# Attention's prologue: order and queues of the first loads, the maxima's rows and the weight pieces

**Profile.** How to read it: one execution, slowest core, us unless ns; L and a number is a source line. 1 busy time by engine, 2 the same in 40 slices (tenths; PEclk the granted TensorE clock), 3 DMA queues, 4 the chain that set the end, 5 groups by cost and what they waited for, 6 DMA issues and landing times. The chain is left out here.

```text
span 2339.8 us, 31553 instructions; the slowest of 8 cores (2320.4 to 2339.8 us)
## 1 busy us (share of the span) xinstructions
PE 1990.4 (85%) x10917; PEld 1204.9 (51%) x11010; DVE 1556.4 (67%) x3292; ACT 1014.0 (43%) x1550; POOL 806.9 (34%) x892
## 2 busy tenths in 40 slices
PE   6898748999999999997756999999758999538868
PEld 5788621222222222222636989888747777412246
DVE  5887637999999999992662444444337775436633
ACT  3454514777777777775531222222122231106720
POOL 3457864232221111100352333333335542156210
PEclk9999956999999999998867999999969999658979
DMA  4024552122211211202532010100040000243110
GB/s 122 1 77 120 174 141 75 47 69 66 76 40 42 66 33 37 58 3 64 163 141 73 21 42 22 42 21 28 14 125 24 27 19 10 76 122 101 48 48 9
DMA packets 116722, 145.47 MB, mean 62 GB/s; under 512 B 22516, under 2 KB 91380, under 8 KB 115926
## 3 DMA queue, kind: packets, MB, share of 16 engines
q1 hardware_dynamic: 92982, 106.66, 15.3%
q0 software_dynamic: 23584, 36.80, 5.6%
HBM read 94.02 MB, written 49.03 MB: 61 GB/s over the span
## 5 line engine op out<-in xcount | busy, mean ns | idle before, releaser
L1211 DVE TENSOR_REDUCE f_fa_pm<-f_fa_ring 128x1 f32<-128x512 f32 x1152 | 732.1, 683 | 78.5 <-PE f_fa_ring L1290 69.0
L1181 ACT ACTIVATE f_fa_probs<-f_fa_score 128x1024 f32<-128x1024 f32 (+1 forms) x640 | 566.0, 937 | 329.6 <-PE f_fa_score L1310 328.9
L1290 PE MATMUL f_fa_ring<-f_fa_ks,f_fa_qs 64*128 64x512 bf16 x1152 | 276.3, 406 | 61.6 <-DMA f_fa_qs<-ffn_qk 55.0
L1310 PE MATMUL f_fa_score<-f_fa_qs,f_fa_ks 98*128 98x512 bf16 (+1 forms) x1059 | 301.8, 390 | 30.0 <-DMA f_fa_qs<-f_fa_neg 14.4
L1323 PE MATMUL f_fa_acc<-f_fa_probs,f_fa_va 128*32 128x512 f32 (+1 forms) x2560 | 320.8, 574 | 3.2 <-ACT f_fa_probs L1181 1.0
L1290 PEld LDWEIGHTS f_fa_ring<-f_fa_ks,f_fa_qs 64*128 64x128 bf16 x1152 | 66.6, 93 | 395.9 <-DVE f_fa_pm L1211 277.1
L1124 POOL COPY f_fa_va<-f_fa_values 128x256 f32<-128x256 f32 x40 | 15.8, 395 | 507.3 <-PE f_fa_acc L1323 482.3
L1310 PEld LDWEIGHTS f_fa_score<-f_fa_qs,f_fa_ks 98*128 98x128 bf16 (+1 forms) x1152 | 90.7, 98 | 177.4 <-issue 78.5
L1863 POOL TENSOR_TENSOR fe_hl<-fe_v,fe_hh 128x384 fp32r<-128x384 f32 x88 | 88.9, 1017 | 103.0 <-ACT fe_hh L1902 102.8
L1944 DVE SCALAR_TENSOR_TENSOR fe_acc<-fe_ex,fe_row,fe_acc 128x256 f32<-128x256 f32 x132 | 63.9, 484 | 86.7 <-PE fe_ex L2019 83.3
L2709 POOL TENSOR_TENSOR ra_prod<-ra_q 128x1024 f32<-128x1024 f32 x32 | 72.8, 2277 | 101.4 <-ACT ra_q L2750 100.9
(11 more groups left out here) (448 smaller groups left out, 4444.9 us busy)
## 6 DMA issues: line engine op xcount, KB each, us to landing
ffn_qk<-fr_parts SPq DMA_DIRECT2D x96, 128.0 KB, 2.3
f_fa_ks<-ffn_qk SPq DMA_DIRECT2D x80, 128.0 KB
f_fa_raw<-w POOLq DMA_DIRECT2D x20, 512.0 KB, 5.9
fe_row<-sorted_rows SPq DMA_DIRECT2D x11, 780.0 KB, 4.5
f_fa_qs<-ffn_qk SPq DMA_DIRECT2D x128, 64.0 KB
f_fa_ks<-ffn_qk POOLq DMA_DIRECT2D x160, 32.0 KB, 2.9
f_fa_values<-ffn_values SPq DMA_DIRECT2D x5, 1024.0 KB, 12.6
fr_x<-x SPq DMA_DIRECT2D x8, 512.0 KB, 9.7
```

The costliest lines, as they stand in the source:

```text
L1181: nc.scalar.activation(probs[(2 * k + h) % 4][:, :], score[h][:, :], ACT.Exp, scale=SCALE).then_inc(exp_done, 1)
L1211: nc.vector.tensor_reduce(pm[:, j % 2, j // 4, j // 2 % 2:j // 2 % 2 + 1], bank(x)[:, :], AX.X, ALU.max).then_inc(ring_read, 1)
L1290: nc.tensor.matmul(bank(x)[:, :], qs[u % NB][rows, h, p * P:(p + 1) * P], ks[u % NB][rows, h, half * G:(half + 1) * G], start=True, stop=T ...
L1310: mm = nc.tensor.matmul(score[h][:, q:q + G], ks[u % NB][rows, h, k * P:(k + 1) * P], qs[u % NB][rows, h, q:q + G], start=True, stop=True)
```

**Starting point.**

- time, median of 3 (lowest to highest): 2344.46 us (2335.55 to 2508.96)
- the profiled execution's own time: 2341.56 us
- its span, slowest core (all cores): 2339.8 us (2320.4 to 2339.8)
- busy: PE, DVE, ACT, POOL: 85%, 67%, 43%, 34%
- first attention: entry, first matmul, first matmul of the second pass: 317.02, 335.14, 367.83 us
- second attention: the same: 2067.60, 2081.57, 2105.41 us
- granted clock from 317 to 368 us: 0.50

**Reference program.**

```python
q = apply_rope((src @ Wq) heads); k = apply_rope((src @ Wk_c @ Wk) heads); v = (src @ Wv_c @ Wv) heads   # 16 heads of 16
attn = softmax(einsum('bhqd,bhkd->bhqk', q, k) / sqrt(16), axis=-1)
sa = einsum('bhqk,bhkd->bhqd', attn, v) @ Wo
x = rmsnorm(src + sa, norm1_w)        # shared and routed experts follow
```

**Change tried.** Unit 0's two key loads stay with SyncE and its four query loads are issued by ScalarE. The identity goes behind the keys. Behind it come the values of sequence 0, unit 1's loads and the four DMAs of unit 0's maxima; the other sequence's values (first call only) and the loads of units 2 to 4 follow. On GpSimd the fills and value copies of units 2 to 4 come without their loads; then it waits until the maxima's rows of unit 0 are in, issues the remaining rows of units 2 to 4, and then weight pieces 0 and 1. TensorE waits for the identity only ahead of the first transposition of maxima.

```diff
@@ -1037,22 +1037,29 @@
         def bank(x):
             return ring[place[x] % 3]
 
+        def load_keys(eng, u):
+            for h in range(2):
+                two = qk_d[1, 2 * u + h, 0:2].rearrange("(o b) d t -> o (b d) t", o=1)
+                eng.dma_start(ks[u % NB][MAIN[h]:MAIN[h] + 64, h], two.broadcast_to([2, 2 * DH, T])).then_inc(loaded[u % NB], 16)
+
+        def load_queries(eng, u):
+            for h in range(2):
+                for part in range(2):
+                    eng.dma_start(qs[u % NB][MAIN[h] + 32 * part:MAIN[h] + 32 * part + 32, h],
+                                  qk_d[0, 2 * u + h, part:part + 1, :, 0:query_tokens].broadcast_to([2, DH, query_tokens])
+                                  ).then_inc(loaded[u % NB], 16)
+
         @block.sync
         def _(sp):
-            sp.dma_start(ident[:, :], w["ident"]).then_inc(ident_in, 16)
-
             def load(u):
 
+                if u == 0:
+                    load_keys(sp, 0)
+                    return
                 if u >= NB:
                     sp.wait_ge(score_made, (u - NB + 1) * 2 * KT)
-                q, k, at = qs[u % NB], ks[u % NB], u % NB
-                for h in range(2):
-                    of_q, of_k = qk_d[0, 2 * u + h, :, :, 0:query_tokens], qk_d[1, 2 * u + h]
-                    sp.dma_start(k[MAIN[h]:MAIN[h] + 64, h], of_k[0:2].rearrange("(o b) d t -> o (b d) t", o=1).broadcast_to([2, 2 * DH, T])
-                                 ).then_inc(loaded[at], 16)
-                    for part in range(2):
-                        sp.dma_start(q[MAIN[h] + 32 * part:MAIN[h] + 32 * part + 32, h],
-                                     of_q[part:part + 1].broadcast_to([2, DH, query_tokens])).then_inc(loaded[at], 16)
+                load_keys(sp, u)
+                load_queries(sp, u)
 
             def load_values(b):
                 if b >= NV:
@@ -1077,12 +1084,13 @@
                              V[:, b % NV, 0:QT, :]).then_inc(heads_out, 16)
 
             load(0)
-            for b in range(NV):
+            sp.dma_start(ident[:, :], w["ident"]).then_inc(ident_in, 16)
+            load_values(0)
+            load(1)
+            max_rows(0)
+            for b in range(1, NV):
                 load_values(b)
-            for u in range(1, 3):
-                load(u)
-            max_rows(0)
-            for u in range(3, NB):
+            for u in range(2, NB):
                 load(u)
             for u in range(units):
                 if u + 1 < units:
@@ -1143,13 +1151,16 @@
             pool.wait_ge(va_ready, 1)
             set_rows(1)
             load_rest(1)
-            load_piece(0)
-            load_piece(1)
             values(1)
             for i in range(2, NB):
                 set_rows(i)
+                values(i)
+
+            pool.wait_ge(rows_in[0], 64)
+            for i in range(2, NB):
                 load_rest(i)
-                values(i)
+            load_piece(0)
+            load_piece(1)
 
             def split_piece(n):
 
@@ -1188,6 +1199,7 @@
                     act.wait_ge(ring_made, place["result", u - 1] + 1)
                 nc.scalar.copy(osb[:, :], acc[:, :]).then_inc(osb_ready, 1)
 
+            load_queries(act, 0)
             for u in range(units):
                 for k in range(KT):
                     exps(u, k)
@@ -1270,8 +1282,6 @@
 
         @block.tensor
         def _(pe):
-            pe.wait_ge(ident_in, 16)
-
             def free(x):
 
                 if place[x] >= 3:
@@ -1292,6 +1302,8 @@
 
             def turn_maxima(u):
                 x = ("maxima", u)
+                if u == 0:
+                    pe.wait_ge(ident_in, 16)
                 pe.wait_ge(mx_ready, u + 1)
                 free(x)
                 nc.tensor.transpose(bank(x)[0:2 * QT, 0:P], mx[:, :], ident[:, :]).then_inc(ring_made, 1)
```

**Estimate beforehand.** It took the change to act on the starts of the two attentions, stretches of about 50 and 38 us. 21 us gained and about 24 us lost gave no change: 2343 us, range 2332 to 2354.

**After the run.** Change in run time: +0.6%.

The changed kernel takes 2356.85 us (median of 35 runs) against 2352.32 us (35 runs). Disturbed runs, which blur both medians, are left out of the ratio: 1.006, 95% interval 1.0045 to 1.0074, or some 14 us slower.

A forecast was written before the change was run, and what follows sets the result against it.

The forecast's parts named there:

- 21 us of gains: Starts of both attentions: unit 0's loads 6 and 4 us sooner, plus 11 us less waiting for maxima's rows.
- the weight pieces' wait: ScalarE at piece 0, which lands some 17 us after the rows: stalls about 10 us, second attention 14, returning all gain.
- the earlier rows: Unit 0's second pass: waits of 4.16 and 8.50 us for the maxima's rows mostly go, 11 us gained.
- the strongest way to slower: Values 1, delayed loads and pieces collide, load 2 late, clock longer at half, both attentions: about 25 us, 2368 us.
- 6 and 4 us from unit 0's loads: Attention starts: one value load behind the queries instead of two, and six loads side by side, save 6 and 4 us.
- the 30.55 us of idle time: First attention's start: TensorE's 30.55 us wait, read as waiting for unit 0's queries.
- the step's copy: ScalarE's copy: about 3 us earlier than before in the first attention, 6 us later in the second.
- The later clock: The clock, at half through the prologue, may rise later too; no size of its own.

**Why the prediction was wrong.**

It said no change, 2343 us, as 21 us of gains would be given back by the weight pieces' wait. The kernel became 0.6% slower, some 14 us, beyond noise.

**The main cause.** SyncE issues its DMAs in order. The four small DMAs of unit 0's maxima had stood ahead of the loads of units 3 and 4 already; the change puts them ahead of the second sequence's values and unit 2's loads too, and holds these back until the maxima exist, 38.6 us after the attention's entry. In the 12 us before, and the 5 in which the rows are on their way, the DMA engines are 0.12 and 0.03 busy; with SyncE's order of before they were 0.21 and 0.16. The loads drain slowly, so they are still in the queue when unit 1's maxima are ready, and unit 1's second pass waits 10.62 us for its rows. With the weight pieces put back alone that wait grew to 13.39 us, in the second attention from 1.76 to 15.63 us, and the kernel stayed at 1.0066 of the time before. With SyncE's order put back too, no wait over 3 us was left there in the first attention, 6.78 us were left in the second (7.77 before the change), and the ratio was 0.9977 (each ratio is to the kernel before on the same chip). So with the pieces early the new order by itself costs 0.0089, some 21 us: the gain of unit 0 is paid back, and more, at unit 1. With the pieces late, putting SyncE's order back takes the ratio from 1.006 to 1.0018 only, some 10 us, as the stall at the pieces stays. In the second attention there is no second sequence, so there unit 2's loads are the only ones newly held back, and they are enough for the longer wait. With part of the loads moved later still, the wait passed on to unit 2 (14.61 us) and the kernel took 1.0167 of the time before.

**The step that failed: the earlier rows were counted as 11 us of gain.** The two waits at unit 0's second pass did go (4.16 and 8.50 us before, under 1 us after), and it started 4.8 and 8.0 us earlier. But they went at the cost of the loads behind, and I did not ask what stands in front of the next unit's rows. I had this only as the strongest way to slower, as a late load of unit 2; it was unit 1's rows, in the same queue. And part of the gain did not need the new order: with SyncE's order of before and only the weight pieces late, the first attention's wait for unit 0's rows was gone as well, and 3.4 to 4.1 us of the second's were left.

**The second step that failed: 6 and 4 us from unit 0's loads.** Measured: nothing. The first matmul came 17.56 us after the entry instead of 18.11, and in the second attention 14.46 instead of 13.97. (Of the 30.55 us of idle time that I read as the wait for the queries, only these 18.11 lie behind the entry.) I took the two value loads of 1 MB for the competitor. In the changed kernel one of them is gone from there, and in the last 4.5 us of the wait the DMA engines are only 0.13 busy at 48 GB/s, two engines' worth of sixteen; the matmul comes no earlier. Each load writes two copies with the copies as outermost dimension, and a second queue did not raise that share. With each copy as a transfer of its own, the first matmul came after 10.41 us, the wait at unit 1 of the first attention was gone, and the kernel took 0.993 of the time before, although the order and the late pieces stayed. So the slow loads are also why holding them back costs so much.

The Trainium skill, page "DMA: Bandwidth & Descriptors", section "Rules for kernel authors", says that an outermost dimension smaller than 16, such as a leading broadcast of that many copies, confines the whole DMA to at most that many engines; the trace agrees, with 0.13 and 0.14 of sixteen while such loads, or the rows sent behind them, are awaited. The same section says that spreading DMAs over several issuing engines brings no bandwidth, only issue time; the trace agrees, with 17.56 us against 18.11.

**The pieces: the mechanism was right, its share of the loss was not.** I expected ScalarE to stall some 10 and 14 us for piece 0; it stalled 9.10 and 17.43 us. (That the step's copy would come 3 us earlier than before and 6 us later does not follow from my own terms, which give about no change and 2 to 3 us later; it came 4.5 and 9.5 us later.) With SyncE's order of before, the late pieces alone take the ratio from 0.9977 to 1.0018, some 10 us (the intervals touch: 0.9946 to 1.0008 and 0.9994 to 1.0041), and the attentions' lengths show it more plainly: the first gets 6.1 us longer, the second 7.6. But with the new order no further cost of the pieces shows in the ratio (1.0066 with the pieces early, 1.006 with them late; the lengths differ by 4.0 and 2.4 us): the second pass has to wait for unit 1's rows anyway, and much of the stall at piece 0 passes in the same time. Two costs that overlap must not be added, and removing one of them can show nothing. My sum booked the whole loss to the one that I had seen.

**What is not settled.** The remaining rows of units 2 to 4, which GpSimd issues later, were late in every run, so their price is not known; with the order and the pieces put back and these rows still late, the kernel was no slower than before. The later clock that the prediction named was not priced by a run of its own, but little is left for it: in the medians over the cores, the second pass's earlier start, the stall at piece 0 and the wait at unit 1 make up 13.8 of the 14.1 us by which the first attention grew, and 3.9 of the 4.6 us of the second.

**What to carry to other kernels.**

A small urgent transfer put ahead of bulk loads on an in-order queue moves those loads by the whole time that it waits for its data; ask first what the queue would have done meanwhile, and which urgent transfer comes next behind the pile. When an engine waits for a DMA, read the share of the DMA engines in that very stretch: a low one, with loads still outstanding, is a reason to ask whether the transfers are cut for few engines; here neither a second queue nor another order helped that. Where two waits may overlap, undo each alone and both together before giving either a price.

**What was not expected of the hardware.**

In the last 4.5 us of the wait for unit 0's loads, the DMA engines moved 48 GB/s at a busy share of 0.13. With the values beside them the engines had moved 247 GB/s for 4 us, and fell to 48 before these loads were in; cut into one transfer per copy, unit 0's loads, with the values and unit 1's loads beside them, ran in a stretch of 5 us at 278 GB/s in all and were in 1.4 us behind it. Issuing is blocked too: the two key loads of unit 1 held SyncE's queue for 12.13 us behind unit 0's, where two key loads into an empty queue took 1.17 us.
